# Columns of a turn copied to fixed places, loops for wide groups moved, and layer 0's batch update put into slots of the next step

## The edit

At the start of a turn VectorE copies the turn's columns to fixed places (`lane_t`, `val_t` or `typ_t`, `marks_t`) and its instructions address these; the sixteen tile numbers of a turn are loaded into sixteen registers at once. The inverse turn does the same with the marks and the registers. The loops for wide groups are built only into the turns ahead of the main ones, and into the inverse turns that run after layer 0; where any group is wide, all turns of layer 0 run in the loop ahead. The update of a batch of layer 0, until now between two steps, is cut into units that the engines run in slots of the first turn of the next step. The masks and `win_node` share one tile, and two buffers of the last stage move.

```diff
-        def dve_turn(dve, layer, i, units={}):
-            ring, sg, look, lag = RINGS[layer], seg[layer], LOOK, LAG
+        def dve_turn(dve, layer, i, units={}, wide=False):
+            v = nc.vector
+            ring, sg = RINGS[layer], seg[layer]
...
             def add(k):
-                g = i * ring + k
-                lo, to = tiles_of_group(dve, g)
+                lo, to, raw = ranges[k]
                 ps = bank[k % BANKS]
                 dve.drain()
...
-            with dve.If(some_wide(dve) > SPAN - 1):
-                dve.drain()
-                with dve.Fori(0, ring) as k:
-                    wide_group(k)
-                dve.drain()
+            dve.drain()
+            if wide:
+                with dve.If(some_wide(dve) > SPAN - 1):
+                    with dve.Fori(0, ring) as k:
+                        wide_group(k)
+                    dve.drain()
+            more = 4 * (ring + LOOK)
+            v.tensor_copy(lane_t[:, :], dst_lane[:, bass.ds(i * (4 * ring), more)])
+            if layer == 0:
+                v.tensor_copy(typ_t[:, :], typ_n[:, bass.ds(i * (4 * ring), more)])
+            else:
+                v.tensor_copy(val_t[:, :], edge_val[:, bass.ds(i * (4 * ring), more)])
+            v.tensor_copy(marks_t[:, :, :], marks[:, bass.ds(i * ring, ring), :])
             run(units, -1)
+            dve.drain()
+            ranges = None
             for k in range(ring):
-                dve_hot(layer, i * ring + (k + look), slots(layer, k + look))
+                dve_hot(layer, 4 * (k + LOOK), slots(layer, k + LOOK), lane_t, val_t, typ_t)
+                if ranges is None:
+                    ranges = turn_ranges(dve, i)
                 run(units, k)
-                if k >= lag:
-                    add(k - lag)
-            for k in range(ring - lag, ring):
+                if k >= LAG:
+                    add(k - LAG)
+            for k in range(ring - LAG, ring):
                 add(k)
...
+        def turn_ranges(dve, i):
+            dve.load(range_regs, tile_range[0:1, bass.ds(i * len(range_regs), len(range_regs))])
+            lows = [dve.snap(r, min_val=0, max_val=NT - 1) for r in range_regs[0::2]]
+            ends = [dve.snap(r, min_val=0, max_val=SPAN + NT) for r in range_regs[1::2]]
+            return list(zip(lows, ends, range_regs[1::2]))
...
+            dve.drain()
+            v.tensor_copy(marks_t[:, :, :], marks[:, bass.ds(j * RINGS[1], RINGS[1]), :])
+            ranges = turn_ranges(dve, j)
+            dve.drain()
+
             dve.wait_ge(s["rows_in"], j * 16 + 16)
             for k in range(RINGS[1]):
-                g = j * RINGS[1] + k
-                lo, to = tiles_of_group(dve, g)
+                lo, to, raw = ranges[k]
...
+        def first_layer(eng, turn, wide_turn, units=lambda b: {}, inverse_turn=None):
...
+            every = eng.value_load(turns[0:1, 0:1], min_val=0, max_val=TURNS)
+            with eng.If(every > 0):
+                with eng.Fori(0, every) as i:
+                    wide_turn(i)
+            need = eng.value_load(turns[0:1, 1:2], min_val=0, max_val=TURNS)
+            with eng.If(need > every):
+                with eng.Fori(every, need) as i:
+                    turn_at(i, {})
+            with nc.Fori(1, NB, engines=bass.OrderedEngineSet([eng.engine])) as b:
+                done, need = bounds(b)
+                with eng.If(need > done):
+                    turn_at(done, units(b - 1))
+                    inverse(b)
+                    with eng.If(need > done + 1):
+                        with eng.Fori(done + 1, need) as i:
+                            turn_at(i, {})
+                            inverse(b)
+                with eng.If(done + 1 > need):
+                    alone(units(b - 1))
+            alone(units(NB - 1))
...
+            first_layer(act, lambda i, units: act_turn(act, 0, i, units), lambda i: act_turn(act, 0, i),
+                        lambda b: {1: [lambda: copy_aggT(b)], 3: [lambda: x1_spread(b)]})
...
+            first_layer(pe, lambda i, units: pe_turn(pe, 0, i, units), lambda i: pe_turn(pe, 0, i, wide=True),
+                        lambda b: {1: [lambda: transpose_agg(b)], 2: [lambda: agg_product(b)]},
+                        lambda j: inverse_turn_pe(pe, j))
...
+            first_layer(dve, lambda i, units: dve_turn(dve, 0, i, units), lambda i: dve_turn(dve, 0, i, wide=True),
+                        lambda b: {0: [lambda: copy_agg(b)], 2: [lambda: make_x1(b)], 3: [lambda: sum_rows(b)],
+                                   4: [lambda: inverse_counts(b)]},
+                        lambda j: inverse_turn_dve(dve, j, dst_turn))
```

More of the change, by code:

```diff
@@ L95, in gnn_ffn_two_layers @@
         edge_val = sb("edge_val", [P, (NG + MORE) * 4])
-        win_node = sb("win_node", [P, NG])
-        mask_lo = sb("mask_lo", [P, NG])
-        mask_hi = sb("mask_hi", [P, NG])
+        marks = sb("marks", [P, NG, 3])
+        mask_lo, mask_hi, win_node = (marks[:, :, n] for n in range(3))
+        lane_t = sb("lane_t", [P, (RINGS[1] + LOOK) * 4])
+        val_t = sb("val_t", [P, (RINGS[1] + LOOK) * 4])
+        typ_t = val_t[:, 0:(RINGS[1] + LOOK) * 2].bitcast(U16)
+        marks_t = sb("marks_t", [P, RINGS[1], 3])
         inv3 = sb("inv3", [P, NT, 3 * R], BF16)
@@ L143, in gnn_ffn_two_layers @@
         whole_f = sb("whole_f", [1, NB], F32, early_stages)
+        every_f = sb("every_f", [1, 1], F32, early_stages)
         ahead = sb("ahead", [1, NB - 1], F32, early_stages)
@@ L229, in gnn_ffn_two_layers @@
             lists = lists_at[:, P:P + 2 * SLOTS + 4].rearrange("p (a c) -> p a c", a=2)
-            col_val = sb("col_val", [P, 2, SLOTS], F32, last)
-            cwT = win_node[0:NE, 0:2 * P].rearrange("p (t c) -> p t c", t=2)
+            col_val = dst_n[:, 0:4 * SLOTS].bitcast(F32).rearrange("p (a c) -> p a c", a=2)
+            cwT = wide_S[0:NE, 0:2, :]
             sd = sb("sd", [P, 2], F32, last)
@@ L317, in run, with dve_hot @@
                 unit()
-        def dve_hot(layer, g, slot):
+        def dve_hot(layer, c, slot, lane, val, typ):
             S = (S0, S1)[layer]
@@ L338, in dve_first_hots @@
             for k in range(LOOK):
-                dve_hot(layer, k, slots(layer, k))
-        def dve_turn(dve, layer, i, units={}):
-            ring, sg, look, lag = RINGS[layer], seg[layer], LOOK, LAG
+                dve_hot(layer, 4 * k, slots(layer, k), dst_lane, edge_val, typ_n)
+        def dve_turn(dve, layer, i, units={}, wide=False):
+            v = nc.vector
+            ring, sg = RINGS[layer], seg[layer]
             width = (GW, D)[layer]
@@ L348, in add @@
             def add(k):
-                g = i * ring + k
-                lo, to = tiles_of_group(dve, g)
+                lo, to, raw = ranges[k]
                 ps = bank[k % BANKS]
                 dve.drain()
-                dve.wait_ge(sg["mm"], g + (ring + 1))
+                dve.wait_ge(sg["mm"], i * ring + (k + ring + 1))
                 with dve.If(to == lo + 1):
[L356 to L360, removed]
+                    hi = dve.snap(raw, min_val=0, max_val=NT - 1)
+                    v.scalar_tensor_tensor(out=acc_rows(hi), in0=ps[:, 0:width], scalar=marks_t[:, k, 1:2],
+                                           in1=acc_rows(hi), op0=ALU.mult, op1=ALU.add)
+                v.scalar_tensor_tensor(out=acc_rows(lo), in0=ps[:, 0:width], scalar=marks_t[:, k, 0:1],
+                                       in1=acc_rows(lo), op0=ALU.mult, op1=ALU.add).then_inc(sg["added"], 1)
             def wide_group(k):
@@ L366, in wide_group @@
                     if layer == 0:
-                        nc.vector.tensor_tensor(
+                        v.tensor_tensor(
                             G0[:, bass.ds(k, 1), :, D:GW].rearrange("p a j r -> p (a j) r"),
@@ L374, in wide_group @@
                         dve.drain()
-                        nc.vector.tensor_scalar(rel_node[:, :], dst_n[:, bass.ds(g * 4, 4)], tile_base[:, bass.ds(t, 1)],
-                                                None, ALU.subtract)
+                        v.tensor_scalar(rel_node[:, :], dst_n[:, bass.ds(g * 4, 4)], tile_base[:, bass.ds(t, 1)],
+                                        None, ALU.subtract)
                         dve.drain()
@@ L379, in wide_group @@
                             if layer == 0:
-                                hot = nc.vector.tensor_scalar(wide_S[:, j, :], iota[:, :], rel_node[:, j:j + 1],
-                                                              None, ALU.is_equal)
-                            else:
-                                hot = nc.vector.tensor_scalar(wide_S[:, j, :], iota[:, :], rel_node[:, j:j + 1],
-                                                              edge_val[:, bass.ds(g * 4 + j, 1)], ALU.is_equal, ALU.mult)
+                                hot = v.tensor_scalar(wide_S[:, j, :], iota[:, :], rel_node[:, j:j + 1],
+                                                      None, ALU.is_equal)
```

(89 more changed lines are left out.)

16 lines of the change are left out of this document (8 added, 8 removed).

## What the kernel has to compute

```python
edge_index = jnp.stack([src, dst])
x = x + _L0_gnn_ref(_layernorm(x, axis=-1), src, dst, edge_weight, L0_gnn_weight)
x = x + _L0_ffn_ref(_layernorm(x, axis=-1)[None], ...)[0]
x = x + _L1_gnn_ref(_layernorm(x, axis=-1), L1_gnn_W, L1_gnn_W_root, L1_gnn_bias, edge_index, edge_type_8)
x = x + _L1_ffn_ref(_layernorm(x, axis=-1)[None], ...)[0]

# _L0_gnn_ref
msgs = x[edge_src] * edge_val[:, None]
agg = jax.ops.segment_sum(msgs, edge_dst, num_segments=x.shape[0])
return agg @ weight
# _L1_gnn_ref: mean per (node, edge type), one matrix per type
sums = jax.ops.segment_sum(x[src], seg, num_segments=n * r)
mean = (sums / jnp.maximum(cnt, 1.0)[:, None]).reshape(n, r, fin)
out = jnp.einsum('nri,rio->no', mean, W) + x @ W_root + bias
```

## Where the time went without the edit

| | before |
|---|---|
| time, median of 3 | 5580.41 us |
| profiled execution: time / span | 5587.49 / 5585.7 us |
| TensorE (PE) busy | 3794.5 us, 68% |
| VectorE (DVE) busy | 2450.3 us, 44% |
| ScalarE (ACT) busy | 1554.0 us, 28% |
| GpSimd (POOL) busy | 3203.2 us, 57% |
| gathers, both layers | 3136, 2987.6 us, mean 953 ns |
| gathers of layer 0 end | in slice 16 of 40 of the span, near 2230 us |
| granted TensorE clock, mean of the span | 0.83 |

### Profiler output for the unedited kernel

The page is one execution under the profiler, slowest core; times in us unless marked ns, Lnnn a source line. Parts: engine busy times, 40 slices in busy tenths (PEclk is TensorE's granted clock), DMA queues, the critical chain, the costliest instruction groups (busy, mean ns, idle before and its releaser), DMA issues.

```text
span 5585.7 us, 78219 instructions
## 1 busy us (share of the span) xinstructions
PE 3794.5 (68%) x15782; PEld 2934.3 (53%) x15783; DVE 2450.3 (44%) x8387; ACT 1554.0 (28%) x3717; POOL 3203.2 (57%) x3341
## 2 busy tenths in 40 slices
PE   2544445544444445599999458888888787888786
PEld 1433333433333333366666246666766676766575
DVE  7454444544444445322322244544454454444311
ACT  2434343434343333122222101222121122221221
POOL 5776666766666667000000257777777777777254
PEclk9777676777666666699999779999888998999898
DMA  6343434333333333221121433343344334333133
GB/s 194 113 126 113 126 103 127 115 120 112 119 111 111 119 112 120 53 80 71 73 79 68 162 94 114 115 117 116 113 118 117 114 115 118 116 115 116 39 55 45
DMA packets 253743, 595.20 MB, mean 107 GB/s; under 512 B 60857, under 2 KB 115651, under 8 KB 246822
## 3 DMA queue, kind: packets, MB, share of 16 engines
q0 software_dynamic: 162816, 428.03, 27.3%
q1 hardware_dynamic: 70376, 139.85, 6.9%
q10 hardware_dynamic: 20000, 21.50, 1.1%
HBM read 501.71 MB, written 87.44 MB: 105 GB/s over the span
## 4 chain that ended last, share of the span: by engine, by line
PE 31%; POOL 21%; issue 19%; DVEq 10%; DVE 9%; DMA 7%; ACT 2%; ACTq 1%; POOLq 0%; SPq 0%
POOL G L290 21%; PE bank L443 10%; PE bank L1049 6%; DVEq L449 4%; DMA out_dram<-G,S 4%; PE bank L1033 3%; PE bank L1022 3%; PE bank L1092 2%; PE bank L1081 2%; DMA G<-table,idx_slot 2%; PE bank L989 2%; DVE S L327 1%; DVE dst_hot L516 1%; PE bank L977 1%; PE bank L1055 1%
## 5 line engine op out<-in xcount | busy, mean ns | idle before, releaser
L290 POOL DMA_INDIRECT G<-table,idx_slot x3136 | 2987.6, 953 | 1270.4 <-issue 951.0
L443 PE MATMUL bank<-G,S 128*128 128x264 f32 (+1 forms) x6272 | 1741.7, 437 | 652.2 <-ACT G L310 258.6
L443 PEld LDWEIGHTS bank<-G,S 128*128 128x128 f32 x6272 | 1353.8, 220 | 982.3 <-ACT G L310 381.7
L359 DVE SCALAR_TENSOR_TENSOR acc<-bank,mask_lo,acc 128x264 f32 (+1 forms) x784 | 381.7, 487 | 757.1 <-PE bank L443 473.6
L310 ACT ACTIVATE G<-G,edge_val 128x256 f32<-128x256 f32 x1568 | 665.6, 496 | 0.0
L531 PE MATMUL bank<-inv_win,dst_hot 128*128 128x24 bf16 x1568 | 110.7, 186 | 756.3 <-DVE dst_hot L516 756.3
L651 POOL TENSOR_TENSOR ln_rs<-ln_ve,minus_half 128x2 f32<-128x2 f32 x50 | 34.8, 697 | 834.9 <-DVE ln_ve L1527 834.9
L531 PEld LDWEIGHTS bank<-inv_win,dst_hot 128*128 128x128 bf16 x1568 | 72.4, 107 | 809.1 <-DVE dst_hot L516 809.1
L330 DVE TENSOR_SCALAR S<-iota,dst_lane,edge_val 128x128 f32<-128x128 f32 x1576 | 445.0, 358 | 19.0 <-issue 17.5
L327 DVE TENSOR_SCALAR S<-iota,dst_lane 128x128 f32<-128x128 f32 x1576 | 358.7, 304 | 88.2 <-issue 88.2
L1081 PE MATMUL bank<-qT,wx 128*128 128x256 f32 x1536 | 363.5, 391 | 0.0
(11 more groups left out here) (275 smaller groups left out, 3566.2 us busy)
## 6 DMA issues: line engine op xcount, KB each, us to landing
table<-Y SPq DMA_DIRECT2D x200, 256.0 KB, 2.0
G<-table,idx_slot POOLq DMA_INDIRECT x3136, 2.8
wx<-dst_dram SPq DMA_DIRECT2D x45, 1024.0 KB, 6.0
wx<-in_W ACTq DMA_DIRECT2D x16, 512.0 KB, 13.0
wx<-in_x SPq DMA_DIRECT2D x5, 1280.0 KB, 13.3
table<-acc SPq DMA_DIRECT2D x5, 1280.0 KB, 6.4
x_dram<-wx SPq DMA_DIRECT2D x25, 256.0 KB, 2.2
dst_hot<-x_dram SPq DMA_DIRECT2D x25, 256.0 KB, 2.9
```

Of the source, the lines that this page charges most:

```text
L290: pool.indirect_dma_start(G[:, k, j, 0:D], None, table[:, :], bass.IndirectOffsetOnAxis(ap=idx_slot[:, k, j:j + 1], axis=0),).then_inc(gat ...
L359: nc.vector.scalar_tensor_tensor(out=acc_rows(lo), in0=ps[:, 0:width], scalar=mask_lo[:, bass.ds(g, 1)], in1=acc_rows(lo), op0=ALU.mult, o ...
L443: mm = pe.matmul(bank[k % BANKS][:, 0:width], S[:, k % HOTS, j, :], G[:, k, j, 0:width], start=(j == 0), stop=(j == 3))
```

## On the chip

Run time went down by 3.7%.

The changed kernel takes 5374.34 us (median of 4 runs, 5371.47 to 5378.25) against 5580.38 us for the kernel before on the same chip: a ratio of 0.9629, 95% interval 0.9612 to 0.9646, or 206.0 us less. The profiled execution has a span of 5374.4 us.

What follows compares the result with a forecast made beforehand. The prediction took GpSimd's gathers, held up by a ring nobody empties, to bound layer 0, and TensorE's chain layer 1. From 5580 us it took 160 for layer 0 and 25 for layer 1: 5395 us, range 5300 to 5500.

Steps and rivals of the forecast that it cites:

- What bounds layer 0: In layer 0 GpSimd's gathers, 1.25 us each, floor a 32-gather turn at 40.0 us; the unemptied ring costs 204 us.
- The size: Layer 0 gains 160 of at most 204 us, as GpSimd runs nearly without a break at some 41 us a turn.
- What frees the time: In layer 0 the batch update, 12.9 us once in a 92.05 us step, goes under gathers; a turn's registers load once.
- How the inverse turn got short: In layer 0 VectorE spends 16.0 us in the inverse turn, largely loading two registers per group at 0.54 us.
- VectorE's slack: VectorE's load falls well below 40 us a turn, leaving slack for added copies and loads, 1 to 2 us each.
- Layer 1: TensorE's chain for about three quarters of the shown window; shorter VectorE stretches may give 1%, about 25 us of 2300.
- The way to the other side: Sixteen-register loads and code jumps cost VectorE 3 us a turn in layer 1, layer 0 gains 90: 5640 us; slower 0.07.

## Afterwards

### Why the prediction was right, and where its reasons were wrong

The prediction said 5395 us, 5300 to 5500. The kernel takes 5374.34 us, against 5580.38 us before: 206.0 us less, where 185 were forecast. The main cause is the new inverse turn (the work of VectorE and TensorE after a turn of layer 0 that finds each edge's inverse count for layer 1): put alone into the kernel before, it brings 162.4 us. The batch update, which the prediction named first, brings little.

- **What bounds layer 0: right.** It said that GpSimd's gathers, one every 1.25 us, set a floor of 40.0 us a turn, and that the ring of eight groups fell behind because nobody emptied it. The turn went from 45.0 to 40.5 us in the stretch from 400 to 1600 us, and the waits for a slot in layer 0 went from 236.9 to 51.0 us.
- **The size: 160 us expected in layer 0, 175.0 us found, in part by luck.** GpSimd's first work after layer 0 starts at 2180.72 instead of 2355.75 us. The 160 us were counted from the pace of the gathers, some 41 us a turn instead of 45.0, whatever it is that empties the ring. The reasons given for reaching that pace put the update first; with everything of the change but the new inverse turn the time is 5548.48 us, outside the range.
- **What frees the time: this step failed.** It said that "the change lays the update under gathers that pace the turn anyway", and named the update, 12.9 us a step, first. The update of a batch of nodes goes from VectorE to TensorE, ScalarE and back. The main cause is the inverse turn. With the inverse turn alone put back into the changed kernel the time is 5548.48 us, 174.1 us more; with the new inverse turn alone in the kernel before it is 5421.51 us, 162.4 us of the 206.0. Putting the update back between the steps costs 21.6 us. The update is not hidden for the engine that matters: VectorE works in order and waits 6.61 us for TensorE's product inside the turn as well, so its turn with the update is 13.2 us longer than the one without.
- **How the inverse turn got short: right in kind.** The prediction did name its loads of two registers at 0.54 us, and said that the 16.0 us of an inverse turn were largely these; by its own figure eight loads are 4.3 us of them, about a quarter. A group of edges went from 1.30 to 0.57 us, and an inverse turn with its lead-in from 15.85 to 11.88 us. With the sixteen registers loaded at once and the marks still at computed addresses the time is 5406.32 us, so the copied marks bring 32.0 us; with the old loads as well it is 5548.48 us, so the one load brings the other 142.2 us.
- **VectorE's slack: wrong.** It said that VectorE's load would fall well below 40 us a turn. VectorE's pieces of a step (two turns, two inverse turns, one update), with the waits and pauses in them, add up to 91.9 us before and 81.9 us after, against 80.0 us of gathers for the two turns. It was the limit and is now about level with GpSimd.
- **Layer 1: the amount about right by luck, the place wrong.** It took the layer for TensorE's, from a chain of 120 us, and hoped for 25 us from shorter stretches of VectorE in the main turns. The main turns issue 318 gathers in 400 us before and 319 after, which is the gathers' own pace, so nothing was to be had there. 26.3 us came ahead of them, from four inverse turns that run alone; GpSimd's wait there was 63.65 us before and is 37.51 us after; with the old inverse turn put back it was 61.91 us again.
- **The way to the other side did not come.** It was that the longer load and the jumps between more copies of the code cost VectorE some 3 us a turn in layer 1. The load of sixteen registers takes 1.10 us, less than the 4.2 us of the eight that it replaces, and layer 1 did not become longer: from the gather behind that wait to the end of the span it is 2343.8 us before and 2333.9 us after.

Not settled is which part brings the last 43.6 us, which the new inverse turn alone does not bring (206.0 less 162.4). Nearly all of it lies in layer 0, which with the new inverse turn alone ends 37.8 us later than in the changed kernel. The update's place, the main turn's columns and the wide loops each cost 15.6 to 21.6 us, uncertain by some 3 us, when put back alone into the changed kernel. These need not add up, since each was measured against a floor 2 us a step away.

### What to carry to other kernels

Where a ring of transfers paces a stage, add up what the in-order engine behind it does in one whole step and compare that with the transfers' own pace: here 91.9 against 80.0 us. Every serial piece counts by its length and by how often it comes, and not by how conspicuous its pause is: here two inverse turns of 15.9 us weighed more than one update. Spreading work into slots did little here (21.6 us), as the engine waits in the slot for the same answer. Load the registers of a whole turn at once where little work stands between the loads.

### What the runs showed of the hardware

A load of two registers from the table in on-chip memory took 0.529 us and one of sixteen 1.104 us, so fourteen more registers cost 0.575 us, 41 ns each. The Trainium skill gives about 200 ns per register, even in bulk, for the register loads that it describes ("Runtime: NRT & Kernel Launch", "Instruction fetch mechanics"), which would make sixteen 3.2 us by estimate; the loads of sixteen here took a third of that. The Trainium skill also gives a floor of about 600 ns for a `tensor_load` ("DMA: Bandwidth & Descriptors", "Latency and other measured facts"); the loads of two here lie below it, at 0.529 us in the median and 0.518 us at the least.

The same load weighs differently with what stands around it. In the main turn, where a group takes 1.92 us with the loads gone, one load and the computed addresses in each group made it 2.04 us, and the turn without the update did not become longer (17.24 against 17.50 us, the copies and the one long load being gone as well). In the inverse turn, with 0.58 us of work in a group (0.23 and 0.35), the group grew from 0.57 to 1.34 us with the loads and the addresses back.

At the start of each step VectorE of the changed kernel stands idle for 9.19 us, called issue, before its first copy of the turn (651.98 to 661.17 us in one step); before the change a step had three shorter idle stretches of the name instead: 4.78 us ahead of its first turn, 5.07 us ahead of its second and 3.53 us inside that one (the step from 601.94 us). The Trainium skill says that a taken branch to code outside the fetched window has to wait for a fetch ("Runtime: NRT & Kernel Launch", "Instruction fetch mechanics"). That would fit a jump back over a longer loop, but no run here isolates it.
